# A mixture of experts over images: the loop unrolled into a software pipeline, with the norms behind it done image by image

**Profiler page.** How to read it: one execution, slowest core, us unless ns; L and a number is a source line. 1 busy time by engine, 2 the same in 40 slices (tenths; PEclk the granted TensorE clock), 3 DMA queues, 4 the chain that set the end, 5 groups by cost and what they waited for, 6 DMA issues and landing times. The chain is left out here.

```text
span 19783.7 us, 192622 instructions
## 1 busy us (share of the span) xinstructions
PE 14346.3 (73%) x61092; PEld 8864.5 (45%) x61092; DVE 12216.5 (62%) x14402; ACT 4817.0 (24%) x7430; POOL 10266.8 (52%) x10757
## 2 busy tenths in 40 slices
PE   5777767777776777777676777767775588987585
PEld 3455435444543544454354545445442244443362
DVE  2235775675577467557746755774675488886313
ACT  2422222222222222222222222222222222122212
POOL 0047776776777677677767767776774000000000
PEclk9867767776776677677767767776776698997555
DMA  1012332232233223223322322332332000000000
GB/s 37 18 34 70 91 84 55 76 97 60 69 90 87 54 75 96 61 68 86 89 56 76 96 61 68 86 90 55 78 90 58 6 0 0 0 0 2 5 0 13
DMA packets 784006, 1106.72 MB, mean 56 GB/s; under 512 B 472064, under 2 KB 579809, under 8 KB 782253
## 3 DMA queue, kind: packets, MB, share of 16 engines
q0 software_dynamic: 440320, 864.71, 16.8%
q1 hardware_dynamic: 342792, 231.16, 5.0%
HBM read 1048.14 MB, written 49.00 MB: 55 GB/s over the span
## 5 line engine op out<-in xcount | busy, mean ns | idle before, releaser
L1052 POOL DMA_INDIRECT def_patches<-def2a_table,def_index x3136 | 2990.5, 954 | 1112.4 <-issue 922.4
L1052 POOL DMA_INDIRECT def_patches<-def2b_table,def_index x3136 | 2973.8, 948 | 1004.1 <-issue 938.7
L1698 DVE TENSOR_TENSOR def_patches<-def_patches,def_sums_ps 128x1344 f32<-128x1344 f32 (+3 forms) x1408 | 1974.6, 1402 | 2365.0 <-DMA def_patches<-def1b_table,def_index 756.0
L1194 PE MATMUL pre_ps<-pre_work,attn_value 128*32 128x128 f32 x18432 | 3250.6, 335 | 0.0
L1700 DVE TENSOR_REDUCE def_sums_ps<-def_patches 128x336 f32<-128x1344 f32 (+3 forms) x1408 | 3094.7, 2198 | 48.6
L1194 PEld LDWEIGHTS pre_ps<-pre_work,attn_value 128*32 128x32 f32 x18432 | 2265.2, 134 | 775.1 <-issue 560.8
L1184 PE MATMUL pre_ps<-ident,pre_work 128*128 128x128 f32 x9216 | 2028.1, 359 | 557.0 <-ACT pre_work L1432 528.7
L1439 ACT ACTIVATE pre_work<-pre_ps 128x512 f32<-128x512 f32 x2304 | 1375.5, 597 | 4296.7 <-PE pre_ps L1184 4272.8
L1358 PE MATMUL def_wide_ps<-def_off_w,def_image 128*128 128x98 f32 (+4 forms) x12640 | 2275.5, 316 | 3.6 <-ACT def_image L1492 3.6
L1171 PE MATMUL pre_ps<-attn_turned 64*128 64x512 bf16 x2304 | 869.5, 465 | 1861.7 <-DVE attn_low L1605 1626.1
L1605 DVE CUSTOM_DVE_ANT_0 pre_logits<-pre_ps,attn_bias 128x1024 f32<-128x1024 f32 x1152 | 1410.1, 1224 | 1194.3 <-PE pre_ps L1171 759.3
(11 more groups left out here) (327 smaller groups left out, 15323.0 us busy)
## 6 DMA issues: line engine op xcount, KB each, us to landing
attn_bias<-bias_windows SPq DMA_DIRECT2D x576, 240.0 KB
def_patches<-def2a_table,def_index POOLq DMA_INDIRECT x3136
def_patches<-def2b_table,def_index POOLq DMA_INDIRECT x3136
def_patches<-def1a_table,def_index POOLq DMA_INDIRECT x1600
def_patches<-def1b_table,def_index POOLq DMA_INDIRECT x1600
def_patches<-def0a_table,def_index POOLq DMA_INDIRECT x576
def_patches<-def0b_table,def_index POOLq DMA_INDIRECT x576
def_stage<-mid_normed SPq DMA_DIRECT2D x34, 256.0 KB
```

The costliest lines, as they stand in the source:

```text
L1052: nc.gpsimd.indirect_dma_start(patches[:, n % BUFFERS, (t - first) * s.patch:(t - first + 1) * s.patch], None, v.table[:], bass.IndirectOf ...
L1194: last = nc.tensor.matmul(back[lane:lane + LANE, t * P:t * P + P], value[:, at, h, :], probs_t[:, i % 2, at * P:at * P + P], start=(at == ...
L1698: step.then(v_.tensor_tensor(corners, corners, over(shares, one), ALU.mult))
```

**Timings so far.**

| | before |
|---|---|
| time, median of 3 runs | 19752.91 us (19737.28 to 19768.85) |
| the profiled execution's own time | 19785.53 us |
| its span in the trace | 19783.7 us |
| TensorE busy (matmul) | 14346.3 us, 73% |
| VectorE busy | 12216.5 us, 62% |
| ScalarE busy | 4817.0 us, 24% |
| GpSimd busy | 10266.8 us, 52% |
| mean granted TensorE clock | 0.741 |

**Task.**

```python
t = _to_tokens(x)                            # [16, 1024, 64]
t = t + _ffn(_ln_t(t), ...)                  # _ln_t: norm over 64 channels, eps 1e-5
x = _from_tokens(t, x)
x = x + _conv(_ln_c(x), ...)                 # the next mixer; _ln_c: the same over channels, eps 1e-6

def _ffn(x, Wr, br, W1, b1, W2, b2, gamma, beta):
    ...                                      # routing: top_w, top_i for each image
    h = gelu(einsum('nd,edf->enf', xf, W1) + b1)
    y = einsum('enf,efd->end', h, W2) + b2
    out = einsum('ne,end->nd', w_dense, y).reshape(B, S, D)
    return _layer_norm(out + x, gamma, beta)
```

**Modification.**

`mix_for_images` is written out for 16 images in place of the loop, with two buffers each for tokens, weights, hidden values and mixed values, and a bank of its own for the returned image. TensorE reads `normed` itself, without GpSimd's staging copy, and turns image b+1 between the two matmul groups of image b; image b-1 is given back there too. The second matmul group writes its two pixel halves to the upper and lower 64 partitions of one bank, so four transposes of 128 rows give an image back in place of eight of 64. The output norm (n = 0) and the next channel norm (n = 1) are done image by image, 2 and 4 images behind; gain, bias and the addition to `state` are on GpSimd alone. The three blocks of `layer_norm` behind the loop and at the start of the next two mixers are gone.

```diff
-def mix_for_images(k, name, p, c, w1, w2, b2, picks, chosen):
+def mix_for_images(k, name, c, w, of, picks, chosen, norm_after):
+    norms = 2 if norm_after else 1
+    lag = (2, 4)
+    spans = B + lag[norms - 1]
...
+        @block.tensor
+        def _(pe):
+            def turn(b):
+                if b >= 1:
+                    pe.wait_ge(*tokens_ready.at(b))
+                for j in range(TILES):
+                    last = nc.tensor.transpose(turned[0:C, j * P:j * P + P], k.normed[:, b * TILES + j, :], c["ident"][:])
+                last.then_inc(transposed.sem, 1)
+            def give_back(b):
+                pe.wait_ge(*mixed_copied.at(b + 1))
+                if b >= 1:
+                    pe.wait_ge(*summed.at(b))
+                for j in range(TILES // 2):
+                    last = nc.tensor.transpose(back_ps[:, j * P:j * P + P], mixed[:, b % 2, j * P:j * P + P], c["ident"][:])
+                last.then_inc(returned.sem, 1)
+            turn(0)
+            for b in range(B):
+                for slot in range(2):
...
+                    for at in halves:
+                        last = nc.tensor.matmul(hid[:, slot, at], w1_now[:, b % 2, slot, :], tokens[:, b % 2, at], ...)
+                    last.then_inc(hidden_ready.sem, 1)
+                if b >= 1:
+                    give_back(b - 1)
+                if b + 1 < B:
+                    turn(b + 1)
+                pe.wait_ge(*weighted.at(4 * (b + 1)))
+                if b >= 1:
+                    pe.wait_ge(*mixed_copied.at(b))
+                for slot in range(2):
+                    pe.wait_ge(*gelu_done.at(2 * b + slot + 1))
+                    for half, at in enumerate(halves):
+                        last = nc.tensor.matmul(mixed_ps[half * C:half * C + C, :], w2_weighted[:, b % 2, slot, :],
+                                                act_out[:, b % 2, slot, at], start=(slot == 0), stop=(slot == 1))
+                last.then_inc(mixed_ready.sem, 1)
+            give_back(B - 1)
+        @block.scalar
+        def _(act):
...
+            for b in range(spans):
+                if 1 <= b <= B:
+                    copy_mixed(b - 1)
+                if b < B:
+                    for slot in range(2):
+                        act.wait_ge(*hidden_ready.at(2 * b + slot + 1))
...
+                        nc.scalar.activation(act_out[:, b % 2, slot, :], hid[:, slot, :], ACT.Gelu).then_inc(gelu_done.sem, 1)
+                if b + 1 < B:
+                    copy_tokens(b + 1)
+                if b >= lag[0]:
+                    act.wait_ge(*variance.at(b - lag[0] + 1))
+                    nc.scalar.activation(dev[:], var[:], ACT.Sqrt).then_inc(deviation.sem, 1)
+                for n in range(norms):
+                    one = b - lag[n] + 1
+                    if 0 <= one < B:
+                        act.wait_ge(*centred[n].at(one + 1))
+                        nc.scalar.activation(squares[:, n], k.normed[:, image(one), :], ACT.Square).then_inc(squared[n].sem, 1)
+        @block.gpsimd
+        def _(pool):
...
+            for b in range(B):
+                pool.wait_ge(*scaled[0].at(b + 1))
+                one = k.normed[:, image(b), :]
+                for i, op in ((0, ALU.mult), (1, ALU.add)):
+                    step.then(nc.gpsimd.tensor_tensor(one, one, gain_bc[:, i:i + 1, :].to_broadcast([P, TILES, C]), op))
+                nc.gpsimd.tensor_tensor(k.state[:, image(b), :], k.state[:, image(b), :], one, ALU.add).then_inc(joined.sem, 1)
+        @block.vector
+        def _(dve):
...
+            def centre(n, b, source):
+                one = k.normed[:, image(b), :]
+                step.then(v.tensor_reduce(mean[:, n], source, AX, ALU.add))
+                step.then(v.tensor_scalar(mean[:, n], mean[:, n], 1.0 / C, None, ALU.mult))
+                v.tensor_tensor(one, source, over(mean[:, n], C), ALU.subtract).then_inc(centred[n].sem, 1)
+            weigh(0)
+            for b in range(spans):
+                if b + 1 < B:
+                    weigh(b + 1)
+                scaling = [(n, b - lag[n]) for n in range(norms) if 0 <= b - lag[n] < B]
+                if b >= lag[0]:
+                    for n, one in scaling:
+                        dve.wait_ge(*squared[n].at(one + 1))
+                        step.then(v.tensor_reduce(var[:, n], squares[:, n], AX, ALU.add))
+                    for n, one in scaling:
+                        last = v.tensor_scalar(var[:, n], var[:, n], 1.0 / C, (LN_EPS, CHANNEL_LN_EPS)[n], ...)
+                    last.then_inc(variance.sem, 1)
+                if 1 <= b <= B:
...
+                    v.tensor_tensor(by_half(one), back_ps[:].rearrange(...), by_half(one), ALU.add).then_inc(summed.sem, 1)
+                    dve.wait_ge(*summed.at(b))
+                    centre(0, b - 1, one)
+                if b >= lag[0]:
+                    dve.wait_ge(*deviation.at(b - lag[0] + 1))
+                    step.then(v.reciprocal(inv[:], dev[:]))
+                    for n, one in scaling:
+                        v.tensor_tensor(k.normed[:, image(one), :], k.normed[:, image(one), :], over(inv[:, n], C),
+                                        ALU.mult).then_inc(scaled[n].sem, 1)
+                if norms > 1 and 0 <= b - lag[1] + 1 < B:
+                    one = b - lag[1] + 1
+                    dve.wait_ge(*joined.at(one + 1))
+                    centre(1, one, k.state[:, image(one), :])
...
-        mix_for_images(k, name, p, c, w[of + "W1"], w[of + "W2"], w[of + "b2"], picks, chosen)
-    layer_norm(k, f"{name}_out", k.normed, k.normed, LN_EPS, (w[of + "gamma"], w[of + "beta"]))
+        mix_for_images(k, name, c, w, of, picks, chosen, norm_after)
...
-    layer_norm(k, f"{name}_norm", k.state, k.normed, CHANNEL_LN_EPS)
...
-    dynamic_conv, lambda k, c, w: image_experts(k, c, w, 3),
+    dynamic_conv, lambda k, c, w: image_experts(k, c, w, 3, norm_after=False),
```

More of the change, by code:

```diff
@@ L76, in end, with __init__, then @@
         assert self.n == self.counted.per, (self.counted.sem, self.n)
+class Steps:
+    def __init__(self, counter, engine):
+        self.counter, self.engine, self.n = counter, engine, 0
+    def then(self, instruction):
+        self.n += 1
+        instruction.then_inc(self.counter.sem, 1)
+        self.engine.wait_ge(*self.counter.at(self.n))
+    def end(self):
+        self.counter.used(self.n)
 class Core:
@@ L402 @@
 PICKS = 4
-def mix_for_images(k, name, p, c, w1, w2, b2, picks, chosen):
+def mix_for_images(k, name, c, w, of, picks, chosen, norm_after):
     nc = k.nc
[L409 to L420, removed]
-    with ExitStack() as ctx:
[L422 to L430, removed]
@@ new lines, in mix_for_images @@
+    w1, w2, b2 = w[of + "W1"], w[of + "W2"], w[of + "b2"]
+    transposed, tokens_ready, returned, summed = (
+        k.counter(f"images_{n}") for n in ("transposed", "tokens_ready", "returned", "summed"))
+    norms = 2 if norm_after else 1
+    lag = (2, 4)
+    spans = B + lag[norms - 1]
+    loaded = [[k.counter(f"images_loaded{slot}{at}") for at in range(2)] for slot in range(2)]
+    hidden_ready = k.counter("images_hidden_ready", 2)
+    gelu_done = k.counter("images_gelu_done", 2)
+    weighted = k.counter("images_weighted", 4)
@@ new lines, in mix_for_images @@
+    mixed_ready = k.counter("images_mixed_ready")
+    mixed_copied = k.counter("images_mixed_copied")
+    centred, squared, scaled = ([k.counter(f"images_{n}{i}") for i in range(2)] for n in ("centred", "squared", "scaled"))
+    variance, deviation, gains, joined = (
+        k.counter(f"images_{n}") for n in ("variance", "deviation", "gains", "joined"))
+    pool_steps, steps = k.counter("images_pool_steps"), k.counter("images_steps")
+    with ExitStack() as ctx:
+        gain_bc = k.sbuf(ctx, f"{name}_gain", [P, 2, C])
+        tokens = k.sbuf(ctx, f"{name}_tokens", [C + 1, 2, N])
+        w1_now = k.sbuf(ctx, f"{name}_w1_now", [C + 1, 2, 2, P])
+        w2_now = k.sbuf(ctx, f"{name}_w2_now", [P, 2, 2, C])
+        w2_weighted = k.sbuf(ctx, f"{name}_w2_weighted", [P, 2, 2, C])
+        b2_now = k.sbuf(ctx, f"{name}_b2_now", [P, 2, 2])
+        b2_weighted = k.sbuf(ctx, f"{name}_b2_weighted", [P, 2, 2])
+        act_out = k.sbuf(ctx, f"{name}_act_out", [P, 2, 2, N])
+        mixed = k.sbuf(ctx, f"{name}_mixed", [P, 2, HALF])
+        squares = k.sbuf(ctx, f"{name}_squares", [P, 2, TILES, C])
+        mean, var, dev, inv = (k.sbuf(ctx, f"{name}_{n}", [P, 2, TILES]) for n in ("mean", "var", "dev", "inv"))
@@ L431, in mix_for_images @@
         turned = k.psum(ctx, f"{name}_turned", [P, N])
         hid = k.psum(ctx, f"{name}_hid", [P, 2, N])
-        mixed_ps = k.psum(ctx, f"{name}_mixed_ps", [C, N])
-        back_ps = turned[:, 0:HALF].rearrange("p (t c) -> p t c", c=C)
+        mixed_ps = k.psum(ctx, f"{name}_mixed_ps", [P, HALF])
+        back_ps = k.psum(ctx, f"{name}_back_ps", [P, HALF])
+        halves = [slice(half * HALF, half * HALF + HALF) for half in range(2)]
```

(122 more changed lines are left out.)

**Predicted.** Nothing was taken as full; engines wait for each other. Overlapped, ScalarE with its wait (12 to 13 us) and TensorE limit an image: 254 + 254 + 231 = 739 us replace 1,283, giving 19,210 us, between 19,100 and 19,370.

**Effect.** Faster: a run takes 3.7% less time than it did.

The changed kernel takes 19038.43 us (median of 4 runs, 19011.16 to 19046.58) beside 19760.88 us before (median of 4 runs): ratio 0.9633, interval 0.9616 to 0.965, so 722 us less. The profiled execution took 19036.89 us, with a span of 19035.1 us; the profiled execution before lay 25 us above that median, so the two spans differ by 749 us.

The account below looks back on a forecast made before the run.

Parts of the forecast that it names:

- What is replaced: Three expert stages with their output and channel norms: 3 x 401 + 2 x 40 = about 1,283 us are replaced.
- What VectorE has to do for an image: Expert image loop with both norms: about 8.4 us an image, a little less since GpSimd takes gain, bias and residual.
- Fill and drain: Start and end of the overlapped image loop in the expert stages: 25 and 18 us to fill and drain.
- the time of an image: Overlapped loop of the expert stages: 14.3 us an image, 13.3 us in the last stage.
- its cost at the low clock: TensorE per image: 7.2 + 5.9 us of matmuls, some 2.5 us of transposes; about half at the high clock.
- one more table load: ScalarE per image: 6.9 us plus a 1.28 us load for the square root and two squares, about 9.5 us.
- The wait for VectorE: ScalarE per image: some 3 us between square root and second square, for VectorE's scaling and centring, added to 9.5 us.
- The rival: Expert stages: in-order queues do not overlap, 33 us an image, about 1,650 us, whole about 20,120 us; slower given 0.02.

**Why the prediction was right in its direction and too small in its size.**

The forecast was 19,210 us, between 19,100 and 19,370; measured were 19038.43 us, below that. The gain was 722 us where 540 were forecast.

**The main cause of the gain is the overlap between images.** With the norms left as blocks, the kernel took 19154.32 us with overlapping images and 19530.18 us without: 376 us for the overlap alone (345 us within the three expert stages). TensorE then had the same matmuls done in 116 us a loop in place of 178, as it was granted 0.94 of its clock in place of 0.68, and its idle time fell from 59 to 5 us a loop. Both came with the overlap, the one thing in which the two kernels differ. What is left of the change without any overlap (no staging copy, one copy each of tokens and mixed values, one table load a loop in place of two an image, pixel halves together, a second set of buffers) is worth 250 us; no run took these apart. The norms inside the loop add 96 us with the overlap (128 us within the stages), and nothing clear without it (29 us less by the medians, 9 us more within the stages).

- *What is replaced* (three stages, 1,283 us): 1275 us by the trace. Right.
- *What VectorE has to do for an image* (8.4 us, "a little less" as GpSimd takes gain, bias and addition): 139.8 us for 16 images, 8.7 us. The sum is near, but partly by luck: what GpSimd took over was 28.5 us a stage of VectorE's time (21.8 for gain and bias, 6.7 for the addition), 1.8 us an image, and VectorE's small operations cost about as much more, as the two weighings of an image, 0.59 us each on average where they were 0.25.
- *Fill and drain* (25 and 18 us): 194 us less 16 times 10.4 us is 28 us; in the third stage a slower start at the low clock is part of the 143 us, which less 16 times 7.2 us leaves 28 us. About right in the first two stages, 10 us short in the third.
- **The step that failed is the time of an image: 14.3 us, and 13.3 us in the last stage. Measured were 10.4 and 7.2 us**, which is 62 us in each of the first two stages and 98 us in the third. That is 222 us, of which fill and drain took back some; the three stages were forecast at 739 us and took 530, and by the medians the gain was 180 us larger than forecast. Two terms were too large, TensorE's and ScalarE's, and the one that set the pace, a chain through VectorE, was in the sum only as a wait of some 3 us on ScalarE.
  - *TensorE* was put near its cost at the low clock, 7.2 + 5.9 us of matmuls and 2.5 us of transposes. (The group of 5.9 us was not all at the low clock: its weight loads came 0.85 us apart and the last after 0.55 us.) In the third stage an image needed 3.70 + 1.94 + 0.60 + 1.04 = 7.3 us of it, at the full clock, and with the norms as blocks most images took 6.81 us, as the ends of the groups overlap. The forecast named the cost at the full clock, but took 14.3 us without working it out from either level.
  - *In the first two stages of the changed kernel the clock decided little.* It was 0.77 on average, and images at whose start TensorE gave back and turned at the low clock took 10.4 us like those at the full one. Only one image after the first in each of them had its first matmul group at the low clock too: that group took 7.20 us, and in the first stage the image 13.0 us.
  - *The second matmul group* has its halves on different partitions of one bank, and they ran together: 1.94 us, against 3.65 us with both halves sent to the same partitions. That matters in the last stage alone, 17.6 us; in the first two, where TensorE is not the limit, 0.5 us. The Trainium skill says as much in "TensorEngine Tiling (Array Packing)", section "Key Properties": tiles operate independently and can run matmuls in parallel. With these two times the trace agrees.
  - *ScalarE* was given "one more table load", 9.5 us an image. It has two loads an image as before, and its two copies fell from 2.5 to 1.7 us, so it was busy 115.4 / 16 = 7.2 us. In the kernel before, the copy of the tokens had a load of its own (16 in each stage); written out after the Gelu it has none. The Trainium skill's page "ScalarE: Activation LUTs", section "Table sets: the hidden batching unit", says that copy and identity are in every set; the changed kernel agrees, with 16 copies of tokens in a stage and no load ahead of them, while the loop before had a load ahead of that copy all the same.
  - *The wait for VectorE* of some 3 us was there (2.88 us before ScalarE's second square), but ScalarE was not what set the pace. With the square root replaced by a copy, so that both loads went, most images took 10.26 us in place of 10.40 in the first two stages, and 7.20 us as before in the third: ScalarE waited longer for VectorE instead.
  - *What set the pace is a chain that closes on itself once an image*: ScalarE's copy of the mixed values, then VectorE's work from weighing the next weights to the last centring, then ScalarE's square and the next copy. VectorE waits for that copy because the copy reads its bias from one of the two buffers that the next weighing writes. With both norms VectorE's part is 9.1 us of the 10.4. With the channel norm taken out of the loop, most images of the second stage took 7.20 us, and the first two stages together got 27 us shorter although two blocks of 39 us came back. In the third stage the same chain, with one norm, has 5.9 us on VectorE and closes after 7.20 us; there TensorE waits 0.33 us a turn for the weights and ScalarE 0.32 us for the centring, and with no norm in the loop an image took TensorE's own 6.81 us.
- *The rival*, that in-order queues do not overlap and the kernel gets slower at 33 us an image: they did overlap: in a stretch of 20 us of the third stage (18980 to 19000 us) TensorE was busy for 19.0, ScalarE for 18.9 and VectorE for 17.6 us. Even with the overlap taken away, norms in the loop, an image took 21.6 us and the kernel 19501.82 us, still 279 us less than before.

That ScalarE and TensorE are both busy for about 7 us of the third stage's 7.2 us does not make them its limit: taking 2.6 us of loads off ScalarE left the turn at 7.20 us. TensorE is next in line: with 1.7 us more work in the second matmul group it became the limit, at 8.52 us. No run gave the weights a third buffer, which may open this chain; that is not tested.

Which clock the overlapped loop would get could not be read from the kernel before. Its linear attention was granted 0.90 with TensorE busy 88%, its dynamic convolution 0.50 with TensorE busy 81%. In the lines below, from the windows view of the kernel before, the numbers are window, length and TensorE's busy time, and the clock is the third from the end.

```profile
15680.00:17813.00 2133.00, 1886.02 (x5608) 955.10 (x5608) 1822.29 (x1402) 437.53 (x910) 17.53 (x30) 0.90 0.00 0
18640.00:19240.00 600.00, 485.45 (x1746) 398.59 (x1746) 89.14 (x206) 81.39 (x86) 16.38 (x28) 0.50 0.00 0
```

**What to carry to other kernels.**

Where a loop leaves TensorE waiting at a mixed granted clock, cost the overlapped loop at both levels of the clock, and not with one number between them: without norms in the loop the overlap took the clock here from 0.68 to 0.94, and with both norms in it from 0.55 to 0.77. Then look for the chain through other engines that closes on itself once a turn (here: copy, weights, norms, square, copy), even if no engine in it is full, and ask of each piece of work moved under the matmuls whether it fits in the turn or lengthens it: the output norm made a turn 0.4 us longer and its block of 73 us went; the channel norm cost 3.2 us a turn, 51 us for 16, where its block was 39 us. Count table loads in the new order of calls rather than adding to the old count.

**What the runs showed of the hardware that was not expected.**

The first VectorE operation of an image, 128 by 64 numbers, took 1.17 us in stage 1 of the changed kernel and 0.25 us in the kernel without norms in the loop, where GpSimd does nothing; its twin 1.3 us later took 0.26 us. GpSimd's addition to `state` (1.26 us from 15297.25) was running when the slow one began at 15297.39, and ended as it did. In the third stage both were slow, 0.93 us from 18989.51 and 1.19 us from 18990.60, beside two GpSimd operations that lasted from 18989.13 to 18991.74 us. The Trainium skill's page "SBUF — State Buffer", section "SBUF: two separate sides", says that VectorE and GpSimd share a pair of ports which one of them holds for a whole instruction; by that rule the trace agrees, but no run here took the two apart by itself. These operations stand in the chain that sets the pace, so the gain, bias and addition on GpSimd may not be free there; what they cost was not measured.
